# A wait of POOL for its own scatters at the end of its program

## The diff under test

POOL's program gets one more instruction behind the last scatter: it waits until `scattered` has reached 16 x 28. SP's wait for the same value stays.

```diff
             for t in range(NP):
                 gp.wait_ge(S["sum_done"], min(t + E, NI))
                 scatter(t)
+            gp.wait_ge(scattered, 16 * NP)
```

## The program it belongs to

```python
x = x + ga * attention(layernorm(x) * (1 + ca) + sa)
h = layernorm(x) * (1 + cb) + sb
probs = softmax(h @ Wg)                      # 4096 tokens, 8 experts
tok2exp = ...                                # each expert takes its best T/E tokens, the rest their argmax
out = 0
for e in range(8):
    gate = where(tok2exp == e, weights, 0)
    out = out + gate * (gelu(h @ W1[e]) @ W2[e])
x = x + gb * out
```

## Baseline

| | |
|---|---|
| median of three runs | 236.51 us (235.86 to 236.67) |
| the profiled execution: its own time | 237.87 us |
| the profiled execution: its span | 236.1 us |
| PE busy | 182.1 us (77%) |
| DVE busy | 176.5 us (75%) |
| POOL busy | 150.8 us (64%) |
| ACT busy | 132.2 us (56%) |
| POOL's 28 scatter instructions (line 422) | 27.6 us busy, mean 986 ns |

### Its profile

The page is one execution under the profiler, slowest core; times in us unless marked ns, Lnnn a source line. Parts: engine busy times, 40 slices in busy tenths (PEclk is TensorE's granted clock), DMA queues, the critical chain, the costliest instruction groups (busy, mean ns, idle before and its releaser), DMA issues.

```text
span 236.1 us, 4343 instructions
## 1 busy us (share of the span) xinstructions
PE 182.1 (77%) x1161; PEld 143.4 (61%) x1161; DVE 176.5 (75%) x661; ACT 132.2 (56%) x425; POOL 150.8 (64%) x236
## 2 busy tenths in 40 slices
PE   0878988999799999947386779996679989998000
PEld 0635767878569988846234265664468879997000
DVE  1889989999995899999888988899204998555100
ACT  2159984366646889952987873324425766874000
POOL 8698836457563566664399990027777777777771
PEclk9999999999979999975557555999979999999955
DMA  5895000000010000000056334003333332111110
GB/s 174 254 293 171 0 3 1 0 3 0 2 47 0 0 4 0 1 3 0 0 170 190 89 89 133 3 0 90 96 104 114 99 106 101 58 44 60 55 45 22
DMA packets 16968, 15.49 MB, mean 66 GB/s; under 512 B 1905, under 2 KB 14321, under 8 KB 16945
## 3 DMA queue, kind: packets, MB, share of 16 engines
q1 hardware_dynamic: 14288, 9.70, 13.7%
q0 software_dynamic: 2240, 5.51, 7.6%
q10 hardware_dynamic: 416, 0.01, 0.1%
HBM read 8.92 MB, written 6.29 MB: 64 GB/s over the span
## 4 chain that ended last, share of the span: by engine, by line
PE 44%; DVE 32%; ACT 7%; issue 7%; POOL 5%; DMA 2%; POOLq 1%; DVEq 0%; ACTq 0%
PE pH L974 7%; DVE scr L1309 6%; PE pQ L983 6%; PE pQ L881 5%; POOL out_dram L422 4%; PE pH L804 3%; PE pQ L815 3%; DVE t L1134 3%; DVE x_sb L1190 3%; PE pH L871 2%; DVE rows L1030 2%; DVE bn L1022 2%; DVE x_sb L1136 2%; DVE t L1132 2%; PE pQ L796 2%
## 5 line engine op out<-in xcount | busy, mean ns | idle before, releaser
L419 POOL DMA_INDIRECT rows<-table_dram,gidx x28 | 28.9, 1032 | 24.9 <-DVE gidx L1401 16.7
L422 POOL DMA_INDIRECT out_dram<-rows,gidx x28 | 27.6, 986 | 8.5 <-issue 5.8
L974 PE MATMUL pH<-x_sb,hid 128*128 (+1 forms) x140 | 22.5, 283 | 1.1 <-ACT hid L637 0.9
L983 PE MATMUL pQ<-ew,u 128*128 (+1 forms) x140 | 22.2, 281 | 1.2 <-ACT u L651 0.8
L983 PEld LDWEIGHTS pQ<-ew,u 128*128 128x128 f32 x140 | 18.4, 191 | 3.1 <-issue 1.9
L651 ACT ACTIVATE u<-pH 128x256 f32<-128x256 f32 x35 | 13.4, 383 | 11.5 <-PE pH L974 11.4
L974 PEld LDWEIGHTS pH<-x_sb,hid 128*128 128x128 f32 x140 | 18.4, 191 | 2.2 <-issue 2.0
L1450 DVE SCALAR_TENSOR_TENSOR t<-pQ,wslot,scr 128x128 f32<-128x128 f32 x35 | 12.2, 348 | 10.0 <-PE pQ L983 9.7
L524 ACT ACTIVATE sqj<-pQ 128x128 bf16<-128x128 f32 x60 | 15.8, 283 | 6.6 <-PE pQ L796 3.3
L287 POOL TENSOR_TENSOR yr<-yv,neghalf 128x4 f32<-128x4 f32 x16 | 17.0, 1064 | 1.3
L373 POOL TENSOR_TENSOR scr<-feat,z 128x512 f32<-128x512 f32 x8 | 9.6, 1203 | 12.6 <-DVE z L1167 12.6
(11 more groups left out here) (331 smaller groups left out, 539.7 us busy)
## 6 DMA issues: line engine op xcount, KB each, us to landing
table_dram<-x_sb SPq DMA_DIRECT2D x9, 256.0 KB, 2.8
x_sb<-in_L_attn_x_dram SPq DMA_DIRECT2D x8, 256.0 KB, 5.2
table_dram<-rows SPq DMA_DIRECT2D x7, 256.0 KB, 2.4
ew<-in_L_ffn_W_dram SPq DMA_DIRECT2D x2, 512.0 KB, 9.2
w1d<-in_L_ffn_W_dram SPq DMA_DIRECT2D x1, 1024.0 KB, 11.6
rows<-table_dram,gidx POOLq DMA_INDIRECT x28, 2.8
out_dram<-rows,gidx POOLq DMA_INDIRECT x28
wmod_sb<-in_L_wmod_dram SPq DMA_DIRECT2D x1, 384.0 KB, 4.6
```

The lines of the kernel that those rows point to most:

```text
L419: gp.indirect_dma_start(row[:, t, :], None, table[:, :], bass.IndirectOffsetOnAxis(gidx[:, t:t + 1], 0)).then_inc(gathered[t], 16)
L422: gp.indirect_dma_start(out.rearrange("b l d -> (b l) d"), bass.IndirectOffsetOnAxis(gidx[:, t:t + 1], 0), row[:, t, D:2 * D], None).then_ ...
L974: mm = te.matmul(pH[i % 2][:, f * P:(f + 1) * P], wcur[:, i % RW, f * P:(f + 1) * P], xt[:, bass.ds(i - e, 1), :], start=True, stop=True)
L983: mm = te.matmul(pQ[i % 2][:, 0:D], eh[:, i % 2, f * P:(f + 1) * P], ew[:, bass.ds(e, 1), f * D:(f + 1) * D], start=(f == 0), stop=(f == 1))
```

## Timing with the edit

The kernel now needs 0.59% more time.

The kernel after takes 237.70 us (median of 7 runs, 236.91 to 238.04), the kernel before 236.16 us (7 runs, 235.57 to 236.67; the three runs known before the change had a median of 236.51 us). The estimated ratio is 1.0059, with a 95% interval of 1.0042 to 1.0076: slower by 0.6%, or 1.4 us. The two medians themselves lie 1.54 us apart, which is within that interval.

A forecast was written before the change was run, and what follows sets the result against it. The prediction took POOL's last scatter, its 4.65 us drain tail and the closing semaphores to bound the kernel. To the 236.51 us base it added +0.7 us, between no change and 1.3 us slower: 237.2 us, range 233.5 to 238.1 us.

The forecast's parts named there:

- Where the path ends: End of the program: POOL's last scatter, then a tail of 4.65 us in POOL's DRAIN, then the closing semaphores.
- No scatter moves: POOL's scatters: the added wait stands behind them and ahead of the DRAIN, so none of them shifts in time.
- How much of the tail is work that waits for nothing: POOL's 4.65 us tail: taken as fixed work for the greater part, likeliest case between two readings, +0.7 us.
- all of it work: POOL's tail is done whatever has landed, so it starts 1.3 us later: 237.8 us; slower had chance 0.40.
- 3.4 us of work behind a landing that the drain has to await: POOL's tail: 1.3 us of waiting, then 3.4 us of work; nothing changes, 236.5 us; within 0.3% had chance 0.28.
- The drain as short as another engine's: POOL's DRAIN, long only from transfers in flight, shrinks to ACT's 0.412 us: 233.6 us; faster had chance 0.32.
- The landing: Last scatter: lands about 1.3 us after POOL's instruction ends, 231.21 to 232.5 us by SP's wait.

## Review

### Why the prediction was right in direction and short in size

**The main cause.** With all 28 scatters landed before it starts, the drain at the end of POOL's program still takes 4.638 us, the same as the 4.65 us that it takes behind the last scatter when nothing waits. It does not wait for the scatters to land. Before, it ran while the last scatter landed; the added wait makes POOL stand idle for the landing first. The drain starts 1.46 us behind the last scatter instruction, and the tail, from the end of that instruction to the end of the drain, grows from 4.65 to 6.10 us: 1.45 us, where the estimated ratio of 1.0059 gives 1.4 us. A change of order takes most of it away: with a drain put between the last scatter and the same wait, so that the work is done before POOL waits, the tail was 4.9 us, and the kernel took 1.0018 of the time before (0.9986 to 1.0049).

**Where the path ends: right.** The prediction held that the end is set by POOL's last scatter, then POOL's drain, then the closing semaphores, and that SP's wait for the scatters, met 3.4 us before POOL's drain ends, sets nothing. After the change the drain ends at 231.1 + 4.638 = 235.74 us and the closing semaphores come at 235.8 to 235.9 us.

**No scatter moves: right as far as the runs show.** The profiled executions before and after differ by 1.57 us at the last scatter, but two kernels with the same program up to there differ by 1.3 us as well. An estimate for the median execution agrees: the kernel before's 236.16 us is 1.71 us under its profiled execution's 237.87 us, in which the last scatter ended at 231.21 us; with the same tail, it ends at 229.5 us in the median one. In the profiled execution after, which took its median's time, it ended at 229.64 us.

**How much of the tail is work that waits for nothing: wrong in size.** This is the step that missed. The prediction weighed two readings of the 4.65 us, all of it work (1.3 us slower) or 3.4 us of work behind a landing that the drain has to await (no change), and put the likeliest case between them, at +0.7 us. All of it is work: 4.638 us after the landing, and 4.69 us behind 4.5 us of other POOL work. So the delay, priced at 0.7 us, measured 1.4 us. The trace of before could not decide it, as the landing and the first 1.3 us of the drain fall together there. Besides, the wait costs a little more than the landing, which the prediction left out: a branch comes with it, and between the wait met at about 230.9 us and the drain's start at 231.1 us lie about 0.2 us.

In part the forecast of 237.2 us came near the measured 237.70 us by luck. Neither reading of the tail gives +0.7 us; it is a middle between them. And it was added to a base of 236.51 us, where seven runs have 236.16 us. The reading that held, all of it work, had been priced at 237.8 us. The direction was held with little confidence too: slower had a chance of 0.40, faster 0.32.

**The drain as short as another engine's: the rival fell.** That the drain was long because it met transfers in flight would have given 233.6 us. It was 4.638 us with all of POOL's scatters landed. That the other engines drain in 7 to 712 ns told nothing of POOL's.

**The landing: right.** The last scatter lands about 1.3 us after its instruction has ended (231.21 to 232.5 us before, 229.64 to 230.9 us after). The Trainium skill, Perfetto Trace Analysis, section DMA Instruction — SWDGE (GPSIMD), says that the end which the profile shows for such an instruction is the end of writing the descriptors and not of the data's move. The trace agrees by that 1.3 us.

**The instruction itself: no cost that shows.** With a wait in the same place that is already met, the kernel took 0.9993 of the time before (0.9951 to 1.0036), and the tail was 4.65 us.

### What to carry to other kernels

Read the end of a program from the end of each engine's last own instruction and not from its last wait. The engine whose closing work ends last sets the end, and here a wait ahead of that work lengthened the kernel by all that the wait took. The same wait on SP, whose drain takes 7 ns, was met 3.4 us before POOL's drain ended and cost nothing. If POOL has issued many indirect transfers, leave the wait for their landing to SP, or write a drain of POOL ahead of it (a tail of 4.9 us in place of 6.10 us). A drain's row that seems long has to be cut at the end of the instruction ahead of it before it is read.

### What the runs showed of the hardware

POOL's drain grows with the scatters that POOL has issued: it took 2.433 us after one scatter, 3.495 us after 14 and 4.638 us after 28, 81.7 ns for each. Each scatter moved 128 rows, so these runs do not part the number of transfers from the number of rows. The 28 gathers were always there. The line leaves 2.433 - 0.082 = 2.35 us for them and for anything fixed together. Shared among the gathers that is 84 ns each, which is close to a scatter's share and suggests that they count alike, though they had landed before the scatters; no run varied the gathers, so this is not shown.

The time is taken once: a second drain right behind the first took 41 ns. It does not depend on whether the scatters have landed: 4.65 us straight behind the last one, 4.638 us with all landed. What POOL does in that time no row tells; that it is some clearing away for each transfer fits the numbers, and is only argued. Whether a drain in an earlier idle time of POOL, behind the gathers, would take its share off the end was not tried.
